# Degrees by a matrix product, an earlier fold, layer 1's end in halves, and rows normalised on ScalarE

**Profiler page.** One profiled execution on the slowest core, in us unless ns is written; L12 is line 12 of the kernel. 1 busy time (PEld: TensorE's weight loads), 2 busy tenths in 40 slices (PEclk: granted clock), 3 DMA queues, 4 the chain that ended last, 5 costly groups with the idle time before them and its releaser, 6 DMA issues. The chain is left out here.

```text
span 634.5 us, 13567 instructions
## 1 busy us (share of the span) xinstructions
PE 572.9 (90%) x4006; PEld 419.5 (66%) x4006; DVE 385.3 (61%) x1055; ACT 285.1 (45%) x640; POOL 178.3 (28%) x241
## 2 busy tenths in 40 slices
PE   0787786899999999999997999999999999799898
PEld 0566665666676777767675665666666666577797
DVE  3757885778658676865733105323557889796432
ACT  2324465677667766666652201101134455663200
POOL 4262440001122112312313201101313466686000
PEclk9988897999999999999998899999999999899999
DMA  6654658320222122122225912133333345376165
GB/s 142 130 102 106 155 128 76 85 66 2 50 67 59 42 65 65 32 65 66 51 53 125 244 51 65 47 82 97 111 99 106 75 101 115 83 158 125 45 191 163
DMA packets 96901, 58.54 MB, mean 92 GB/s; under 512 B 63098, under 2 KB 93181, under 8 KB 96785
## 3 DMA queue, kind: packets, MB, share of 16 engines
q1 hardware_dynamic: 83837, 39.66, 28.4%
q0 software_dynamic: 5312, 11.83, 7.8%
q10 hardware_dynamic: 7700, 6.41, 3.7%
HBM read 27.64 MB, written 17.06 MB: 70 GB/s over the span
## 5 line engine op out<-in xcount | busy, mean ns | idle before, releaser
L1021 PE MATMUL ps<-y,adj 125*125 125x512 f16 x1250 | 300.9, 379 | 2.7 <-ACT adj L1362 1.7
L1021 PEld LDWEIGHTS ps<-y,adj 125*125 125x125 f16 (+1 forms) x1250 | 159.0, 136 | 76.5 <-ACT adj L1362 1.8
L1362 ACT ACTIVATE adj<-ps 128x500 f16<-128x500 f32 (+1 forms) x156 | 117.2, 756 | 46.4 <-PE ps L959 42.0
L1849 DVE SCALAR_TENSOR_TENSOR work<-ps,rcnt,work 125x256 f32<-125x256 f32 x100 | 48.1, 483 | 111.8 <-DMA work<-xr_scratch 63.2
L671 POOL TENSOR_TENSOR work<-work 125x256 f16<-125x256 f32 x37 | 32.5, 880 | 207.5 <-ACT work L1313 207.4
L1677 DVE TENSOR_TENSOR work<-work,low_t 128x512 f16<-128x512 f16 x157 | 68.8, 438 | 16.7 <-PE ps L959 14.8
L941 PE MATMUL ps<-wl,work 128*125 128x256 f32 x200 | 60.0, 426 | 19.8 <-ACT work L1320 10.9
L1399 ACT ACTIVATE ps<-work 125x256 f32<-125x256 f32 x50 | 19.7, 394 | 113.0 <-DVE work L1849 113.0
L959 PEld LDWEIGHTS ps<-work 128*128 128x128 f16 x628 | 49.1, 99 | 31.8 <-DVE work L1678 4.8
L1678 DVE TENSOR_TENSOR work<-work,key_t 128x500 f16<-128x500 f16 x157 | 64.8, 413 | 0.0
L959 PE MATMUL ps<-work 128*128 128x125 f16 x628 | 62.8, 222 | 1.1 <-DVE work L1678 0.7
(11 more groups left out here) (217 smaller groups left out, 677.4 us busy)
## 6 DMA issues: line engine op xcount, KB each, us to landing
work<-in_x SPq DMA_DIRECT2D x50, 112.0 KB
work<-xr_scratch SPq DMA_DIRECT2D x50, 112.0 KB
adj<-x_scratch SPq DMA_DIRECT2D x50, 112.0 KB
xr_scratch<-work POOLq DMA_DIRECT2D x25, 125.0 KB, 2.6
x_scratch<-work POOLq DMA_DIRECT2D x25, 125.0 KB, 2.2
xr_scratch<-work ACTq DMA_DIRECT2D x25, 112.0 KB
out<-adj ACTq DMA_DIRECT2D x25, 112.0 KB
y_scratch<-work POOLq DMA_DIRECT2D x20, 125.0 KB, 2.5
```

The source lines that it names most:

```text
L1021: last = pe.matmul(ps[0:TN, j % AGG_BANKS[k], :], adj[0:TN, t, bass.ds(TN * n, TN)], y[0:TN, t, :], start=(t == 0), stop=(t == LAST))
L1362: act.activation(adj[:, :, bass.ds(g * SUB * D5, SUB * D5)].rearrange("p s (q d) -> p q s d", q=SUB), ps[:, BANK[q % GC], 0:SUB * KEYS].re ...
L1849: last = dve.scalar_tensor_tensor(out=o, in0=ps[0:TN, j % AGG_BANKS[k], half * C:(half + 1) * C], scalar=rcnt[0:TN, bass.ds(n, 1)], in1=o, ...
```

**Starting point.**

| | us |
|---|---|
| time, median of 3 runs | 637.07 (635.64 to 637.29) |
| profiled execution, its own time | 636.04 |
| profiled execution, span | 634.5 |
| PE busy | 572.9 (90%) |
| DVE busy | 385.3 (61%) |
| ACT busy | 285.1 (45%) |
| POOL busy | 178.3 (28%) |

**Task.**

```python
def _sage_conv(x, src, dst, W_proj, b_proj, W_l, b_l, W_r):
    xp = relu(x @ W_proj + b_proj)
    msg_sum = segment_sum(xp[src], dst, num_segments=n)
    cnt = segment_sum(ones_like(dst), dst, num_segments=n)
    aggr = msg_sum / maximum(cnt, 1.0)[:, None]
    out = aggr @ W_l + b_l + x @ W_r
    return out / maximum(norm(out, axis=-1), EPS)

h = relu(_sage_conv(_layernorm(x), ...layer 1...))
x = x + _sage_conv(h, ...layer 2...)

# the slice attention: its first two products are folded into one
x_mid = _layernorm(x) @ W_x + b_x                       # by heads
slice_weights = softmax((x_mid @ W_slice + b_slice) / clip(temperature, 0.1, 5.0))
# ... attention among the slices, @ W_out + b_out, and x is added
```

**Change tried.**

- Degrees: VectorE spreads the counts by a mask, one small product brings them to the layout that the sums use, and the trip through DRAM is gone.
- Fold: its loads are issued ahead of layer 1's W_l, TensorE makes it ahead of the first tile, VectorE scales it between the fronts of tiles 0 and 1, and the temperature is broadcast as 8 values instead of 512.
- Layer 1's end: the last chunk's norms are taken in two halves, and tiles 19 and 20 are projected inside the last tile's sum.
- First front: VectorE computes 1/std and -mean/std, and ScalarE normalises the rows ahead of its copy to float16. GpSimd takes the low halves of tiles 20 and 21 too.

```diff
+    LAST_STEPS = {3: (0, -1), 8: (1, -1), 14: (0, 0), 20: (1, 0)}
-    LOWS_BY_POOL = [n for n in range(T) if n >= 11 and n not in (20, 21)]
+    LOWS_BY_POOL = [n for n in range(T) if n >= 11]
...
 # SyncE
             load_weights(w_raw[:, 1], Wr1, w_raw_in[0])
+            sp.dma_start(temp, temperature.rearrange("a h b c -> a (h b c)")).then_inc(fold_in, 16)
+            sp.dma_start(wxT, W_xT).then_inc(fold_in, 16)
+            sp.dma_start(wsl, W_slice).then_inc(fold_in, 16)
+            sp.dma_start(bxT, b_xT).then_inc(fold_in, 16)
+            sp.dma_start(bsl, b_slice.rearrange("(a g) -> a g", a=1)).then_inc(fold_in, 16)
             load_weights(wl[:, :, :], Wl1, weights_in)
...
             turn(1, EARLIER + 1, 1)
+            turn(1, EARLIER + 2, 0)
...
 # GpSimd
-            pool.dma_start(cnt_dram.rearrange("(p c) -> p c", c=T), cnt).then_inc(cnt_out, 16)
-            front_lows(17, 18, 19)
-            pool.wait_ge(cnt_out, 16)
-            pool.dma_start(rcnt[0:TN, :], cnt_dram.rearrange("(t p) -> p t", p=TN), allow_slow_non_contiguous=True).then_inc(cnt_in, 16)
-            front_lows(*range(20, T))
+            front_lows(*range(15, T))
...
 # TensorE
-            pe.wait_ge(weights_in, 16 * 3)
-            pe.wait_ge(w_lows, 2)
-            for n in range(1, 5):
-                front(n, n % 2, (n - 1) // 2)
-
             pe.wait_ge(fold_in, 16 * 5)
...
-            pe.matmul(ps[:, 3, :], ones[0:1, :], rtemp_row.rearrange("a h g -> a (h g)"), start=True, stop=True).then_inc(rt_done, 1)
-            front(5, 1, 2)
+            pe.matmul(ps[:, 3, H:2 * H], ones[0:1, :], rtemp, start=True, stop=True).then_inc(rt_done, 1)
+            pe.wait_ge(weights_in, 16 * 3)
+            pe.wait_ge(w_lows, 2)
+            for n in range(1, 6):
+                front(n, n % 2, (n - 1) // 2)
...
+            pe.matmul(ps[0:TN, 3, T:2 * T], cnt_q.rearrange("p q c -> p (q c)"), of_tile, start=True, stop=True).then_inc(total_done, 1)
...
-                sum_tile(0, CH, 0, general, lambda t: next_steps(CH, 0, t))
-                project(1, EARLIER, 0, EARLIER // 2)
-                for n in range(EARLIER + 1, LAST):
-                    project(1, n, n % 2, n // 2)
-                    times_wl(1, n - 1, (n - 1) % 2)
-                times_wl(1, LAST - 1, (LAST - 1) % 2)
+                sum_tile(0, CH, 0, general, last_steps)
+                project(1, EARLIER + 1, 1, EARLIER // 2)
+                times_wl(1, EARLIER + 1, 1)
+                project(1, EARLIER + 2, 0, EARLIER // 2 + 1)
+                project(1, EARLIER + 3, 1, EARLIER // 2 + 1)
+                times_wl(1, EARLIER + 2, 0)
+                times_wl(1, EARLIER + 3, 1)
...
 # ScalarE
+            def normed_x(n, par):
+                act.wait_ge(shift_ready, n + 1)
+                if not isinstance(n, int) or n >= 2:
+                    act.wait_ge(lows_ready, n - 1)
+                act.activation(xn[:, par, :], x_in[:, par, :], ACT.Identity, bias=shift[:, par:par + 1], scale=rstd[:, par:par + 1]
+                               ).then_inc(xn_ready, 1)
             def rows_high(k, n, par, half_n, src):
+                if k == 0:
+                    normed_x(n, par)
...
+                        if is_chunk(ch, CH - 1) and (j, t) == (2, 20):
+                            part_norms(0, 2)
+                        if is_chunk(ch, CH - 1) and (j, t) == (3, 20):
+                            late_rows(EARLIER)
...
 # VectorE
             def norm_x(n, par):
                 dve.wait_ge(std_ready, n + 1)
-                if later(n, 1):
-                    dve.wait_ge(xn_ready, n)
-                c.link(dve.reciprocal(rstd, std[:, par:par + 1]))
                 if later(n, 2):
-                    dve.wait_ge(lows_ready, n - 1)
-                dve.tensor_scalar(xn[:, par, :], x_in[:, par, :], mv[:, par, 0:1], rstd, ALU.subtract, ALU.mult).then_inc(xn_ready, 1)
+                    dve.wait_ge(xn_ready, n - 1)
+                c.link(dve.reciprocal(rstd[:, par:par + 1], std[:, par:par + 1]))
+                dve.tensor_scalar(shift[:, par:par + 1], mv[:, par, 0:1], rstd[:, par:par + 1], -1.0, ALU.mult, ALU.mult).then_inc(shift_ready, 1)
...
             front(0, 0, 2)
+            dve.wait_ge(fold_done, 1)
+            dve.wait_ge(rt_done, 1)
+            dve.tensor_copy(rtemp_all, ps[:, 3, H:2 * H]).then_inc(rt_ready, 1)
...
             dve.wait_ge(weights_in, 16 * 3)
             front(1, 1, 2)
...
+                        if is_chunk(ch, CH - 1) and (j, t) == (3, 5):
+                            part_rows(0, 2)
```

More of the change, by code:

```diff
@@ L119, in bass_gnn_ffn_kernel @@
     x1_dram = nc.dram_tensor("x1_scratch", (T, TN, C), F32, kind="Internal").ap()
-    cnt_dram = nc.dram_tensor("cnt_scratch", (N,), F32, kind="Internal").ap()
     x_t = x.rearrange("(t p) c -> t p c", p=TN)
@@ L245, in bass_gnn_ffn_kernel @@
         rtemp = r.take([1, H])
-        rtemp_row = r.take([1, H, G])
-        rtemp_all = r.take([P, HG])
+        rtemp_all = r.take([P, H])
+        past5 = r.take([TN, T])
+        from5 = r.take([TN, T])
+        of_tile = r.take([TN, T])
+        in_tile = r.take([TN, 1])
+        q_of = r.take([TN, D5, T])
+        of_q = r.take([TN, D5, T])
+        cnt_q = r.take([TN, D5, T])
         wxs_o = r.take([P, KC, HG])
@@ L268, in bass_gnn_ffn_kernel @@
         std = r.take([TN, 2])
-        rstd = r.take([TN, 1])
+        rstd = r.take([TN, 2])
+        shift = r.take([TN, 2])
         eps = r.take([TN, 1])
@@ L381, in bass_gnn_ffn_kernel @@
             "rt_row", "rt_done", "rt_ready", "fold_done", "fold_ready", "fold_stored"))
-        cnt_out, cnt_in, rcnt_ready, bias_stored = sem("cnt_out"), sem("cnt_in"), sem("rcnt_ready"), sem("bias_stored")
+        rcnt_ready, bias_stored = sem("rcnt_ready"), sem("bias_stored")
         total_done = sem("total_done")
@@ L391, in bass_gnn_ffn_kernel @@
         x_loaded = [sem(f"x_loaded{i}") for i in range(2)]
-        mv_ready, std_ready, xn_ready, h_ready = (sem(n) for n in ("mv_ready", "std_ready", "xn_ready", "h_ready"))
+        mv_ready, std_ready, shift_ready, xn_ready, h_ready = (sem(n) for n in ("mv_ready", "std_ready", "shift_ready", "xn_ready", "h_ready"))
         xpT_done, xpT_ready, xr_done, xr_ready, y_done, hi_ready, lo_ready = (
@@ L438, in bass_gnn_ffn_kernel, with is_chunk @@
         PIECES = (0, 8), (8, 16), (16, EARLIER)
+        def is_chunk(ch, which):
+            return isinstance(ch, int) and ch == which
         def is_last(n):
@@ L481, in _ @@
             turn(0, 0, 0)
[L482 to L486, removed]
             sp.wait_ge(xn_ready, 2)
@@ L539, in _ @@
                 load_rows(y[0:TN, t0:t1, :], y_all[:, t0:t1, :], y_in2[piece])
-                for n in ((EARLIER + 2, EARLIER + 3), (LAST,), ())[piece]:
+                for n in ((EARLIER + 3,), (LAST,), ())[piece]:
                     turn(1, n, n % 2)
@@ L643, in _ @@
             pool.iota(base5, [[D5, 5]], base=0, channel_multiplier=T, **small)
+            pool.iota(past5, [[-D5, T]], base=0, channel_multiplier=1, **small)
+            pool.iota(q_of, [[1, D5], [0, T]], base=0, channel_multiplier=0, **small)
             pool.iota(own, [[1, T]], base=0, channel_multiplier=T, **small).then_inc(consts, 1)
@@ L695, in _ @@
             pool.dma_start(wxs_dram, wxs_half).then_inc(fold_stored, 16)
-            front_lows(15, 16)
-            pool.wait_ge(edge_steps, BY_EDGES["cnt_rows"])
-            pool.dma_start(cnt_dram.rearrange("(p c) -> p c", c=T), cnt).then_inc(cnt_out, 16)
-            front_lows(17, 18, 19)
-            pool.wait_ge(cnt_out, 16)
-            pool.dma_start(rcnt[0:TN, :], cnt_dram.rearrange("(t p) -> p t", p=TN), allow_slow_non_contiguous=True).then_inc(cnt_in, 16)
-            front_lows(*range(20, T))
+            front_lows(*range(15, T))
             def general_tables(k):
@@ L816, in _ @@
             general_sums_back(0, CH, 1)
+            late_lows(EARLIER)
             store_y(EARLIER - 2)
-            late_lows(EARLIER)
+            store_xr(EARLIER - 1)
             late_lows(EARLIER + 1)
-            store_xr(EARLIER - 1)
             store_y(EARLIER - 1)
@@ L824, in _ @@
             store_xr(EARLIER)
+            store_y(EARLIER)
             store_xr(EARLIER + 1)
-            store_y(EARLIER)
+            store_y(EARLIER + 1)
             late_lows(LAST)
             store_xr(EARLIER + 2)
-            store_y(EARLIER + 1)
             store_xr(EARLIER + 3)
@@ L979, in _ @@
             pe.wait_ge(rt_row, 1)
-            pe.wait_ge(edge_steps, BY_EDGES["r0"])
-            pe.matmul(ps[:, 3, :], ones[0:1, :], rtemp_row.rearrange("a h g -> a (h g)"), start=True, stop=True).then_inc(rt_done, 1)
-            front(5, 1, 2)
+            pe.matmul(ps[:, 3, H:2 * H], ones[0:1, :], rtemp, start=True, stop=True).then_inc(rt_done, 1)
[3 more added lines that the diff above has]
+                front(n, n % 2, (n - 1) // 2)
             with pe.Fori(0, 3) as i:
@@ L998, in _ @@
```

(86 more changed lines are left out.)

**Predicted.** The prediction saw room where TensorE isn't kept busy by its own work: the first front and the seam. Fold 4, degrees 3, normalising 1 and seam 3 make 11 us: 637 - 11 = 626 us, range 619 to 634.

**Effect.** New time over old: 0.9899, so faster.

The changed kernel takes 629.82 us (median of 4 runs, 628.86 to 633.1) beside 637.18 us for the kernel before: a ratio of 0.9899, interval 0.986 to 0.9938. The profiled execution took 629.68 us, its span 628.2. Where runs of one kernel lie more than 1.5% above its fastest run, they are left out of its ratio.

What follows compares the result with a forecast made beforehand.

Steps and rivals of the forecast that it cites:

- The degrees: First front: a small product replaces the round trip, whose reload GpSimd issues for 3.83 us; 3 us gained.
- one wait of 3.08 us of TensorE: First front, after GpSimd's 3.83 us issue of the element-wise reload: TensorE waits 3.08 us for transposed rows; 3 us gained.
- The fold at the beginning: Fold moved from between tiles 4 and 5, where weight products alone take 3.78 us, to the start; 4 us gained.
- falls into a time in which TensorE waits: At the start, the fold falls into TensorE's wait for the first transposed rows; part of the 4 us gain.
- The normalising on ScalarE: First front: VectorE gives up 25 operations of 466 ns, ScalarE gets 25 of about 414 ns; net 1 us gained.
- The feared way to the slower side: First front: ScalarE normalises before evicting the projection TensorE waits for, 10 us; fold's gain eaten; 641 us, slower 0.08.
- The other half of that way: At the start: the early loads eat the fold's gain, part of the way to 641 us; slower 0.08.
- The seam between the two layers: Halved norms let tile 20's projection run inside the last sum and the last term load early; 3 us gained.
- gained of the idle time: Seam between the layers: of TensorE's 5.5 us idle there, 3 us are gained.

**Why the total came out as predicted though its terms did not.**

The main cause of the measured gain is the degrees by a product. With the trip through DRAM put back (and with it two low halves on VectorE, 0.4 us each) the kernel took 638.72 us beside 638.61 for the kernel before: a ratio of 0.9997 (0.9966 to 1.0028) against the change's 0.9899 (0.986 to 0.9938), so the whole gain of 1% was gone.

The table has the first front of one execution of each kernel: the us from tile 6 to 19 and from 19 to 24, counted at the start of each tile's second projection product, and VectorE's wait for x between 46 and 104 us.

| kernel | rows normalised on | degrees by | 6 to 19 | 19 to 24 | wait for x |
|---|---|---|---|---|---|
| before | VectorE | DRAM | 45.8 | 21.7 | 4.2 |
| after the change | ScalarE | product | 51.5 | 16.0 | 6.8 |
| after, trip through DRAM put back | ScalarE | DRAM | 47.7 | 21.8 | 7.2 |
| after, fold put back between tiles 4 and 5 | ScalarE | product | 49.2 | 17.2 | 6.1 |
| after, normalising put back | VectorE | product | 46.8 | 15.3 | 1.4 |
| after, normalising put back, a dummy as long on ScalarE | VectorE | product | 48.4 | 16.6 | 1.6 |
| after, four buffers for x | ScalarE | product | 47.2 | 15.9 | 0 |
| before, with the normalising on ScalarE | ScalarE | DRAM | 47.3 | 22.9 | 6.6 |

- **The degrees (forecast 3 us; about 6 by the ratios).** The place was right, the size was read too small, from one wait of 3.08 us of TensorE. With the product tiles 19 to 24 take 15.3 to 17.2 us, with the trip 21.7 to 22.9. The reload hurts beyond that one wait: for 8 us the 16 DMA engines are full (shares of 0.99 and 1.08, 0.39 and 0.50 without it), and the loads of x and the transposes of the tiles behind it come late too. Ahead of it, from tile 6 to 19, the changed kernel's trace was 3.8 us slower than the one with the trip put back. Some 1.5 us of this are a fall of the granted clock to 0.78 and 0.79 between 92 and 100 us, which no other of these traces shows there; the rest stays open.
- **The fold at the beginning (forecast 4 us; nothing measured).** With the fold put back between tiles 4 and 5 the kernel took 629.18 us, a ratio of 0.9876 (0.9818 to 0.9934) to the kernel before, against 0.9899 with the early fold. The step that failed was that it "falls into a time in which TensorE waits". It does start in that time, but its 32 weight products took 7.09 us there instead of 3.78 and the whole fold ends at 21.2 us, so tile 0 came 5.9 us later; the lead left over, 2.5 us at tile 6, was 0.25 us at tile 19.
- **The normalising on ScalarE (forecast 1 us gained; in the traces 1.5 to 4.7 us lost).** With it put back on VectorE the kernel took 627.43 us, a ratio of 0.9843 (0.9796 to 0.989) against 0.9899; the intervals overlap, and put alone into the kernel before it gave 1.0017 (0.9982 to 1.0053), so the time doesn't show the size. From tile 6 to 19 the traces that differ in little else give 51.5 us against 46.8, and 47.3 against 45.8. Two steps of the term failed. The first: the operation was priced as a copy of 414 ns and took 595. By the Trainium skill, page "ScalarE: Activation LUTs", section "What ACT_TABLE_LOAD costs", an activation takes 186 ns and 0.833 ns an element, and about 93 ns for each scale or bias that comes from a column; for 256 elements that makes an estimate of 399 ns for a copy and 585 ns for the normalising. This case's trace agrees, with 416 and 595 ns. The second step: the term looked at ScalarE's and VectorE's time alone. x has two buffers, and each comes free when its tile is normalised; on ScalarE, behind the eviction of y, that is later, the load is late, and VectorE, in order, waits for it ahead of the low half of y that TensorE needs. With four buffers for x, earlier loads and the front's loops written out, which were not parted, that wait was 0, the stretch took 47.2 us with the normalising still on ScalarE, and the ratio was 0.9792 (0.9726 to 0.9858). So the buffers are the likely cause, but not a shown one: with the trip put back VectorE waited for x for 7.2 us and the stretch took 47.7.
- **The feared way to the slower side**, ScalarE normalising ahead of the eviction that TensorE waits for, named TensorE's largest wait in that stretch (11.0 us between 46 and 104 us, 8.0 before), but not what sets the pace. With that order exchanged the kernel had a ratio of 0.9953 (0.9915 to 0.9992) to the kernel before: it became no faster than the change. With four buffers for x the wait was 13.0 us, and the kernel was faster. The other half of that way, a fold whose gain is eaten, came about.
- **The seam between the two layers (forecast 3 us of idle time; 2.4 us measured, but of another kind).** From the first product of layer 1's sums to that of layer 2's it is 233.2 us instead of 235.7. The step that failed is "gained of the idle time": that fell by 0.1 us, to 7.9. The same 1733 products took 2.3 us less, at a granted clock of 1.00 in the seam (2.4 GHz) instead of 0.80 (a part of it at 1.2 GHz). That the number came near is luck. Nor does the new seam always give it: with four buffers for x the clock was 0.73 there and the stretch took 236.0 us, and with the trip put back it was 0.82. This part was read from the traces; it was not undone by itself.

The traces add up: 3.3 us in the first front, 2.4 in layer 1 and the seam, 0.5 behind, which is the 6.3 us between the spans of 634.5 and 628.2 but for rounding. The parts don't add up as neatly, since each was taken in the company of the others. The forecast of 626 us lay within 4 us of the measured 629.82 by luck: one term too large and one of the wrong sign were partly made up by one too small.

**What to carry to other kernels.**

Price an operation that moves to another engine by that engine's row for the same operands, and ask what its end releases: where it frees a buffer, the next load moves with it. A transfer of single elements is to be priced by what it does to the DMA engines for everybody, not by the wait that names it. A lead won early in a pipeline counts only if the stretch behind it doesn't wait for something else. And before a difference of a stretch is given to one part of a change, look at the same stretch in every trace at hand: with the normalising on ScalarE the one from tile 6 to 19 took anything from 47.2 to 51.5 us.

**What the hardware showed that was not expected.**

- The same 32 small float32 products took 3.78 us within the front and 7.09 us at the start, after TensorE had been idle for 4.07 us. The window from 8 to 16 us shows a granted clock of 1.00 (the 2.4 GHz level) all the same. They were not alone in it: tile 0's first projection product took 1.42 us in the kernel before and 1.44 after, where most later tiles take 0.82. What slows them there stays open.
- While GpSimd issued the element-wise reload (3.83 us from 90.67 us in the kernel before), one of VectorE's normalisings took 1.54 us instead of 0.41. By the Trainium skill, page "SBUF — State Buffer", section "Who interferes with whom", a tensor_scalar can take the pair of ports that VectorE shares with GpSimd. The trace agrees in that the slow one begins at 93.06 us, within the issue, and ends 0.1 us behind it. No run here parts it from other causes.
